# Attention's second pass: weight tiles above the diagonal turned by a transposing DMA

## The edit

For strips 1 to 6 (21 turned tiles) ScalarE, after the exponential into a16, waits until aT's buffer is free and for its own last instruction, and issues a transposing DMA from a16 to aT. TensorE's transposes and VectorE's copies of those tiles are gone. The layout of such a tile in aT is by row block first, then column block. The next user of the a16 slot waits for the DMA's landing, and so does the r = 0 block of TensorE. Strip 0's turned tiles and the tiles on the diagonal are as before. The semaphores are two that layer 1 uses later, with its counts raised by these.

```diff
+def _by_dma(s, pos):
+    return s >= 1 and FILL[s][pos][1]
...
 # TensorE, segment (s, r, pos)
                     if r == 0:
-                        if FILL[s][pos][1]:
+                        if _by_dma(s, pos):
+                            b, n = _turned(_turn(s, pos))
+                            tensor.wait_ge(ld_turn[b], n)
+                        elif FILL[s][pos][1]:
                             tensor.wait_ge(dve_te, _unit(s, pos) + 2)
...
+                            o = t * 2048 + (r * 512 + b * 128 if _by_dma(s, pos) else b * 512 + r * 128)
                             ins = tensor.matmul(pfe[i % 2][:, n * 512:(n + 1) * 512],
-                                                aT[s % 2][:, t * 2048 + b * 512 + r * 128:t * 2048 + b * 512 + (r + 1) * 128],
+                                                aT[s % 2][:, o:o + 128],
...
-                            for h in range(2):
-                                if FILL[s + 1][nxt][1] and seg == 6 + 3 * nxt + h:
-                                    if s == 0 and nxt == 0 and h == 0:
-                                        tensor.wait_ge(dve_ct, NCH)
-                                    turn_a(s + 1, nxt, h)
...
 # ScalarE, before it writes a slot of a16 again
             if ri >= 2:
-                scalar.wait_ge(pe_t, SLOT_UNITS[ri - 2])
+                s2, p2 = SLOTS[ri - 2]
+                if _by_dma(s2, p2):
+                    b, n = _turned(_turn(s2, p2))
+                    scalar.wait_ge(ld_turn[b], n)
+                else:
+                    scalar.wait_ge(pe_t, _unit(s2, p2) + (2 if FILL[s2][p2][1] else 1))
...
 # ScalarE, after the exponential of a turned tile
                 ins.then_inc(act_x, 1)
+                if _by_dma(s, pos):
+                    if s >= 2:
+                        scalar.wait_ge(pe_c, 4 * (s - 1))
+                    else:
+                        scalar.wait_ge(pe_e, 4 * (_sb(7, 7) + 1))
+                    scalar.wait_ge(act_x, g + 1)
+                    scalar.dma_start_transpose(out=aT[s % 2][:, t * 2048:(t + 1) * 2048].rearrange("p (k c) -> p k c", k=16),
+                                               in_=a16[:, a0:a0 + 2048]).then_inc(ld_turn[_turned(_turn(s, pos))[0]], 16)
...
 # VectorE, order of its work in strip s
             for pos in range(8):
-                order.append((3 * pos + (7.5 if s + 1 < NCH and FILL[s + 1][pos][1] else 5.5), 0, pos))
+                if s + 1 < NCH and not FILL[s + 1][pos][1]:
+                    order.append((3 * pos + 5.5, 0, pos))
...
 # before and in layer 1, whose transposing loads use the same semaphores
+                for b in range(2):
+                    sync.wait_ge(fg_sem["ld_xn%d" % b], _turns(b))
...
-            tensor.wait_ge(ld_xn[q % 2], 16 * (q // 2 + 1))
+            tensor.wait_ge(ld_xn[q % 2], _turns(q % 2) + 16 * (q // 2 + 1))
```

More of the change, by code:

```diff
@@ L172, in _diag, with _turn, _turns, _turned @@
     return FILL[s].index((s, False))
+def _by_dma(s, pos):
+    return s >= 1 and FILL[s][pos][1]
 def _unit(s, pos):
-    n = sum(2 * (NCH - 1 - r) + 1 for r in range(s))
+    n = sum(1 if r else 2 * (NCH - 1) + 1 for r in range(s))
     for p in range(pos):
-        n += 2 if FILL[s][p][1] else int(p == _diag(s))
+        n += 2 if FILL[s][p][1] and s == 0 else int(p == _diag(s))
     return n
+def _turn(s, pos):
+    return sum(NCH - 1 - r for r in range(1, s)) + sum(FILL[s][p][1] for p in range(pos))
+N_TURNS = _turn(NCH - 1, 0)
+def _turns(b):
+    return 16 * ((N_TURNS + 1 - b) // 2)
+def _turned(n):
+    return n % 2, 16 * (n // 2 + 1)
 def _slot(s, pos):
     return sum(NCH - r for r in range(s)) + sum(FILL[s][p][1] or p == _diag(s) for p in range(pos))
-SLOT_UNITS = [_unit(s, p) + (2 if FILL[s][p][1] else 1) for s in range(NCH) for p in range(NCH)
-              if FILL[s][p][1] or p == _diag(s)]
-N_UNITS = SLOT_UNITS[-1]
+SLOTS = [(s, p) for s in range(NCH) for p in range(NCH) if FILL[s][p][1] or p == _diag(s)]
+N_UNITS = _unit(NCH - 1, NCH)
 def _n_plain(s):
@@ L345, in stage_attn @@
     st_xT = sem("st_xT")
+    ld_turn = [ctx.fg_sem["ld_xn%d" % b] for b in range(2)]
     st_e = [sem("st_e%d" % b) for b in range(4)]
@@ L996, in keep_a @@
             t = FILL[s][pos][0]
[L997 to L1002, removed]
+            vector.wait_ge(pe_f, 8 * NCH)
             for h in range(2):
```

## The program it belongs to

```python
f = xn @ W + b
e = einsum('bsd,btd->bst', f, f) + clip(|s - t|, 0, 10) * 0.01
a = softmax(e, axis=-1)
out = einsum('bst,btd->bsd', a, f)
# then x + out + ffn(xn); a second layer (rotor scan, tree of gates) follows
```

## Baseline

| what | value |
|---|---|
| time, median of 3 runs | 2413.44 us (2412.4 to 2432.39) |
| profiled execution's own time | 2432.43 us |
| span of its slowest core, and of all cores | 2430.9 us, 2403.5 to 2430.9 us |
| PE busy | 2370.6 us, 98% of the span |
| DVE busy | 1630.2 us, 67% |
| ACT busy | 765.4 us, 31% |
| POOL busy | 429.5 us, 18% |
| second pass's multiplications (L693) | 411.7 to 899.3 us, x2048, 453.2 us busy |

### Its profile

The page is one execution under the profiler, slowest core; times in us unless marked ns, Lnnn a source line. Parts: engine busy times, 40 slices in busy tenths (PEclk is TensorE's granted clock), DMA queues, the critical chain, the costliest instruction groups (busy, mean ns, idle before and its releaser), DMA issues.

```text
span 2430.9 us, 37409 instructions; the slowest of 8 cores (2403.5 to 2430.9 us)
## 1 busy us (share of the span) xinstructions
PE 2370.6 (98%) x12996; PEld 1225.6 (50%) x12996; DVE 1630.2 (67%) x2131; ACT 765.4 (31%) x1193; POOL 429.5 (18%) x524
## 2 busy tenths in 40 slices
PE   8999998999999999999999999999799999999999
PEld 5555444544444444444475675756344444444444
DVE  5666656455556772588587887878577876577562
ACT  3455456433332228403151331513112112112211
POOL 1111112223457810000000000001011221121000
PEclk9999999999999999999999999999899999999999
DMA  7788768778777759254619474044932202211210
GB/s 213 199 226 214 182 184 271 209 212 216 211 199 208 204 153 159 69 135 99 142 33 192 89 137 122 24 134 51 232 134 79 87 27 61 87 43 53 78 70 35
DMA packets 133609, 332.75 MB, mean 137 GB/s; under 512 B 42288, under 2 KB 63152, under 8 KB 123440
## 3 DMA queue, kind: packets, MB, share of 16 engines
q0 software_dynamic: 40560, 134.76, 26.9%
q1 hardware_dynamic: 89408, 189.30, 25.9%
q10 hardware_dynamic: 3456, 6.29, 0.8%
HBM read 259.01 MB, written 123.73 MB: 157 GB/s over the span
## 4 chain that ended last, share of the span: by engine, by line
PE 87%; DMA 4%; DVE 4%; issue 2%; ACT 1%; POOL 1%; DVEq 0%; SPq 0%; ACTq 0%; POOLq 0%
PE at_fe L693 17%; PE fg_ps L2141 9%; PE at_fe L657 8%; PE ff_ph L1573 7%; PE ff_ph L1505 7%; PE ff_po L1573 7%; PE at_fe L642 5%; PE ff_po L1514 4%; PE ff_ph L1514 4%; PE fg_po L2157 4%; PE fg_pm L2157 4%; PE fg_ps L2122 4%; PE fg_pm L2166 2%; PE fg_po L2166 2%; DMA fg_sinu<-tab_h 2%
## 5 line engine op out<-in xcount | busy, mean ns | idle before, releaser
L693 PE MATMUL at_fe<-at_fT,at_aT 128*128 128x512 bf16 x2048 | 453.2, 380 | 0.0
L693 PEld LDWEIGHTS at_fe<-at_fT,at_aT 128*128 128x128 bf16 x2048 | 198.7, 98 | 232.6 <-issue 5.9
L657 PE MATMUL at_fe<-at_fC 128*128 128x512 bf16 (+3 forms) x1152 | 236.8, 361 | 2.0 <-ACT at_fC L840 1.0
L2141 PE MATMUL fg_ps<-fg_xn,fg_win 128*128 128x512 bf16 x1024 | 230.1, 379 | 0.0
L2236 ACT ACTIVATE fg_acts<-fg_ps,fg_binc 128x512 bf16<-128x512 f32 x128 | 87.4, 689 | 445.2 <-DVE fg_dec L2324 438.3
L1505 PE MATMUL ff_ph<-ff_xc,ff_sw 128*128 128x512 bf16 x768 | 166.4, 379 | 1.4 <-ACT ff_hC L1677 1.4
L657 PEld LDWEIGHTS at_fe<-at_fC 128*128 128x128 bf16 x1152 | 108.6, 98 | 112.2 <-issue 4.1
L2141 PEld LDWEIGHTS fg_ps<-fg_xn,fg_win 128*128 128x128 bf16 x1024 | 100.2, 98 | 120.6
L2265 DVE TENSOR_TENSOR_SCAN fg_sums<-fg_ones,fg_carry,fg_prod 128x512 f32<-128x512 bf16 x128 | 154.0, 1265 | 1.6 <-POOL fg_carry L2103 1.6
L1440 POOL DMA_DIRECT2D ff_xo<-x x32 | 27.2, 870 | 694.4 <-DMA ff_xo<-x1p_h 694.4
L1699 ACT ACTIVATE ff_hC<-ff_ch,ff_b,at_a 128x512 bf16<-128x512 f32 x160 | 122.0, 810 | 76.5 <-DVE ff_ch L1806 74.9
(11 more groups left out here) (238 smaller groups left out, 3761.1 us busy)
## 6 DMA issues: line engine op xcount, KB each, us to landing
at_ein<-e_h SPq DMA_DIRECT2D x64, 1024.0 KB, 7.8
e_h<-at_est POOLq DMA_DIRECT2D x72, 512.0 KB, 7.5
at_xt<-x SPq DMA_DIRECT2D x32, 512.0 KB, 6.8
x1p_h<-at_xr POOLq DMA_DIRECT2D x32, 512.0 KB, 5.9
ff_xo<-x1p_h SPq DMA_DIRECT2D x32, 512.0 KB, 5.9
ff_xo<-x POOLq DMA_DIRECT2D x32, 512.0 KB, 7.3
x_h<-ff_xo SPq DMA_DIRECT2D x32, 512.0 KB, 5.8
fg_xo<-x_h SPq DMA_DIRECT2D x32, 512.0 KB, 5.8
```

The lines of the kernel that those rows point to most:

```text
L657: ins = tensor.matmul(bank(u)[:, c:512], fC[:, a * 4096 + k * 512 + r * 128:a * 4096 + k * 512 + (r + 1) * 128], fC[:, q * 4096 + k * 512 ...
L693: ins = tensor.matmul(pfe[i % 2][:, n * 512:(n + 1) * 512], aT[s % 2][:, t * 2048 + b * 512 + r * 128:t * 2048 + b * 512 + (r + 1) * 128], ...
L2141: ins = tensor.matmul(ps[j % 4][:], win[:, c * 2048 + j * 128:c * 2048 + (j + 1) * 128], xn[:, x0 + c * 512:x0 + (c + 1) * 512], start=(c ...
```

## A guess before measuring

It took TensorE to bound the second pass: at most about 27 us saved, less 15 to 20 us of waits for late tiles, a net gain near 8 us, gave 2405 us, range 2385 to 2462 us.

## Timing with the edit

Run time went up by 3.6%.

The changed kernel is slower: its time is 1.0358 times that of before, 95% interval 1.0293 to 1.0423. The forecast was 2405 us, range 2385 to 2462; the two executions that the comparison rests on took 2504.6 and 2509.96 us. The median of all six, 2607.78 us, holds four in which the clock of one die was low, and is not used.

A forecast was written before the change was run, and what follows sets the result against it.

The forecast's parts named there:

- TensorE is the bound, and 336 transposes less save it 25.6 us: Second pass: TensorE busy 55.0 of 55 us per strip stretch; dropping 336 transposes at 76 ns saves 25.6, at most 27 us.
- A transpose out of SBUF costs half of the 1 MB one: 3.4 us of the queue, 4.4 us of the DMA engines: The 21 added 0.5 MB DMAs: each estimated at half the 1 MB HBM rows' 6.8 us queue and 8.8 us landing.
- ScalarE needs 38 us for strip 1's six tiles and fits: Strip 1, second pass: per turned tile 4 x 0.71 plus 3.4 us, some 38 us beside two plain tiles, within 55 us.
- DMA demand goes over 1 while strips 1 to 3 are made, and TensorE waits 15 to 20 us: Second pass: transposes add 18 to 26 us per stretch; late tiles make TensorE wait 15 to 20 us at r = 0.
- The way to the other side: 10 us in the queue, two slots hold ScalarE back, 2450 us: Costlier SBUF transposes start strips 1 to 4 each 10 to 20 us late, about 2450 us; slower by over 1%: 0.33.

## Review

### Why the prediction was wrong

The forecast was 2405 us, about 8 us faster; measured was a slowdown of 3.6% (2.9 to 4.2%). The main cause: the transposing DMA, which lands in 4.3 us with nothing beside it, took a median of 16.7 us and up to 44.4 us to land among the pass's other transfers. ScalarE cannot write the third tile before the first has landed, since a16 has two slots; so ScalarE stood still, and then TensorE, in two places. It waited 50.5 us for landings in the first row block (r = 0) of strips, and 35.9 us to turn the tiles on the diagonal, which it still turns itself and which pass through the same two slots. With the score loads cut to a quarter of their bytes landing fell to 7.8 us and the kernel took 0.9966 times the time of before.

- *TensorE is the bound, and 336 transposes less save it 25.6 us.* Right. With the turning left out altogether the pass shrank by 24.9 us and the kernel to 0.9903 of the time.
- *A transpose out of SBUF costs half of the 1 MB one: 3.4 us of the queue, 4.4 us of the DMA engines.* Right for one alone, even cautious (1.8 us of the queue, 2.8 us of 16 engines). Wrong in the pass: the issue held ScalarE's queue for 9.5 us on average, 199 us in all, since it depends on what the DMA engines have in hand. The share of the transposes' queue in the pass was 27.3% of 515 us, 6.7 us of 16 engines each.
- *ScalarE needs 38 us for strip 1's six tiles and fits.* Wrong. The sum had exponentials and issue, but no wait for the slot, and one of the two tiles that it took for plain ones is the diagonal's, which needs a slot too. ScalarE waited 93.7 us for slots in the pass; one issue of 22.28 us alone lay in a wait of 26.92 us.
- *DMA demand goes over 1 while strips 1 to 3 are made, and TensorE waits 15 to 20 us.* This is the step that failed. The oversubscription was seen, its price was not. It was put as bytes that queue up behind others, with a lead of several tiles to absorb it. Yet with two slots at most two such tiles can be under way, and what counts is the latency of each transfer. TensorE waited 86.4 us in place of 15 to 20: 50.5 us at r = 0, and 35.9 us at the tiles on the diagonal, where the forecast saw no wait. The pass is 114.8 us longer than with the turning left out: 88.2 us more idle time and 27.1 us more busy time. Of the latter 22.4 us are the same 2048 multiplications, 467.8 us busy where they took 445.4, at a mean granted clock of 0.91 in place of 1.00.
- *The way to the other side: 10 us in the queue, two slots hold ScalarE back, 2450 us.* The mechanism was this one, and the 9.5 us in the queue hit it; but it was taken as a cost of SBUF as source, and the time fell short by 55 us.

The rivals. The loss does not need ScalarE's stream held at the issue: with the queues exchanged, so that SyncE issued the transposes and ScalarE the score loads, no transpose held ScalarE and the kernel took 1.0584 times. The size of the score loads' packets is not the cause: 2 KB in place of 8 KB gave 1.0315 (GpSimd's packets were not changed). For the narrowing of GpSimd's weight loads (float32 to bf16) as such there is no sign: plain loads gave 1.0194, narrowing ones of half the columns 1.0147, at about the same bytes read. What does count is the bytes beside the transpose and how the transposes are issued among them: with SyncE issuing each transpose ahead of the next score load, in one queue and with every byte still moved, landing stayed at 23.1 us or less and the kernel took 0.9987 times, no loss and no gain.

Open: why the engines move less when transposes stand among other transfers, 120 GB/s at a share of 0.93 in one stretch of the pass, where before one had 207 at 0.83. The 256-byte packets of the transposes took 52 ns on average in the pass, 22 ns alone and 24 ns with the score loads cut to a quarter; 8% of them took over 100 ns each, and what holds these up no run shows. Open too: how much of SyncE's run comes from the order and how much from the one queue. A small kernel with eight such pairs took 6% longer in two queues than in one, which makes the order the likelier; it was not tried in the pass by itself. More slots for a16 were not tried either, as this kernel's layout of SBUF has no room there.

The Trainium skill, Advanced Engine Details and Errata, section "X-Bar Transpose (TRN2)", calls transposing DMAs as fast as regular ones, at 350 to 400 GB/s. The trace does not agree for this shape: eight with nothing beside them moved 4.20 MB in 63.9% of 34.7 us, 189 GB/s while busy, and no fortieth of that time shows more than 215 GB/s.

### What to carry to other kernels

A DMA that replaces work of an engine inside a loop with two buffers is to be priced by its landing time under the load of that stage, not by its size or its landing alone; here the factor between landing alone and in the pass was four. If the DMA engines are well used there already (a share of 0.7 to 0.8 here), ask how many tiles may be in flight, and which other work passes through the same buffers. Try the urgent transfer ahead of the bulk load in the same queue, which took the loss away here. And a gain of 1% on the bounding engine does not pay for a risk on a latency that nobody waited for before.

### What the runs showed of the hardware

- ScalarE's and SyncE's queues on the DMA engines took turns packet by packet: 442 packets of 256 bytes against 442 of 8 KB in 10 us, so that one 0.5 MB transpose lasted as long as nearly all of 16 MB of loads (45.9 us). Beside GpSimd's stores it was 10400 packets against 2410.
- The issue of a transposing DMA holds the issuing engine for 1.3 to 1.9 us with idle DMA engines, and for up to 38.7 us with busy ones (SyncE's, with the queues exchanged). A 1 MB plain load took 0.32 us to issue in the kernel before, and 0.33 us in that same run with busy engines.
- Alone, the 256-byte packets of a transposing DMA took 22 ns on average and 18 ns at the median; in the pass 52 ns and 18 ns. The landing grew by the few packets that stalled, 8% over 100 ns.
- A plain or a narrowing load beside it makes a difference in the small kernel: landing 7.5 us beside plain bf16 loads, 15.1 us beside narrowing ones that read twice the bytes.
